# Graph attention: GpSimd's fills between gathers taken out

## The diff under test

The helper `space`, its tile and its semaphore go. The copy of the weights stays where it was, behind the second gather of each quad; the other three places between gathers are left empty. Nothing replaces the fills.

```diff
-                spacer = sb(ph, "spacer", [P, P], bf16)
...
-                consts, dve_ready, pool_go, block_s, spaced = s.many(5)
+                consts, dve_ready, pool_go, block_s = s.many(4)
...
-                        def space(n, u):
-
-                            wait(g, spaced, n * 3 * GQ + u // 4 * 3 + max(u % 4 - 1, 0))
-                            g.sem_inc(pool_go, 1)
-                            g.memset(spacer[:, :], 0.0).then_inc(spaced, 1)
-
...
-                                    if u % 4 != 1:
-                                        space(n, u)
-                                    elif not isinstance(m, int) or m >= 0:
+                                    if u % 4 == 1 and (not isinstance(m, int) or m >= 0):
                                         weights(m, w_par, quad)
```

## The program it belongs to

```python
src = jnp.concatenate([src0, ar])      # 100,000 edges and 6,250 loops
dst = jnp.concatenate([dst0, ar])
for l in range(L):                     # L = 2
    xn = _layernorm(h, ln1_g[l], ln1_b[l])
    q, k, v = ...                      # n x 8 heads x 32 each
    scores = jnp.einsum('ehd,ehd->eh', q[dst], k[src]) * scale
    m = jax.ops.segment_max(scores, dst, num_segments=n)
    ex = jnp.exp(scores - m[dst])
    z = jax.ops.segment_sum(ex, dst, num_segments=n)
    attn = ex / z[dst]
    agg = jax.ops.segment_sum(attn[:, :, None] * v[src], dst, num_segments=n)
    ...
```

## Baseline

| what | value |
|---|---|
| median of 3 runs | 5020.22 us (5015.9 to 5023.49) |
| profiled execution, its own time | 5023.23 us |
| its span | 5021.5 us |
| busy: GpSimd / TensorE / VectorE / ScalarE | 3750.0 (75%) / 3661.3 (73%) / 3651.9 (73%) / 2130.1 us (42%) |
| gathers (L872) | x1760, 1787.1 us busy, 333.6 us idle before them, of it 163.1 put down to the fill and 152.6 to issue |
| fills (L852) | x1320, 292.3 us busy, mean 221 ns |
| copies of the weights (L845) | x440, 127.5 us busy, mean 290 ns, 70.5 us idle before them |
| gather, from issue to landing | median 3.6 us, longest 6.9 us |

### Profiler output for the unedited kernel

How to read it: one execution, slowest core, us unless ns; L and a number is a source line. 1 busy time by engine, 2 the same in 40 slices (tenths; PEclk the granted TensorE clock), 3 DMA queues, 4 the chain that set the end, 5 groups by cost and what they waited for, 6 DMA issues and landing times. The chain is left out here.

```text
span 5021.5 us, 86568 instructions
## 1 busy us (share of the span) xinstructions
PE 3661.3 (73%) x17590; PEld 2903.7 (58%) x17591; DVE 3651.9 (73%) x9884; ACT 2130.1 (42%) x5069; POOL 3750.0 (75%) x4715
## 2 busy tenths in 40 slices
PE   1596777777777688888685777777777677777759
PEld 0344555555555477887443555555555466667646
DVE  3586898988888766666475898988998644444458
ACT  0112565565556433333113565665656333333312
POOL 2215888888888467777787888888888288888857
PEclk9898999999999989999896999999999888888879
DMA  3356666666666456676576666666666366666657
GB/s 109 116 194 201 198 198 199 197 196 191 195 200 195 122 127 130 140 144 139 110 156 175 199 199 197 196 196 190 200 198 196 93 126 128 126 126 128 126 151 231
DMA packets 664333, 833.97 MB, mean 166 GB/s; under 512 B 138349, under 2 KB 504361, under 8 KB 664013
## 3 DMA queue, kind: packets, MB, share of 16 engines
q0 software_dynamic: 261248, 480.06, 40.8%
q1 hardware_dynamic: 369907, 322.55, 21.0%
q10 hardware_dynamic: 32860, 28.05, 2.0%
HBM read 749.33 MB, written 130.59 MB: 175 GB/s over the span
## 5 line engine op out<-in xcount | busy, mean ns | idle before, releaser
L872 POOL DMA_INDIRECT kv<-kv_scratch,src_u x1760 | 1787.1, 1015 | 333.6 <-POOL spacer L852 163.1
L1143 PE MATMUL sum_p<-msg,hot_s 128*128 128x273 f32 x3520 | 964.0, 416 | 687.1 <-issue 402.3
L1331 POOL DMA_INDIRECT sum_scratch<-ysum,dest x700 | 1099.2, 1570 | 280.6 <-issue 175.9
L1143 PEld LDWEIGHTS sum_p<-msg,hot_s 128*128 128x128 f32 x3520 | 645.2, 195 | 946.2 <-issue 579.1
L1131 PE MATMUL qe<-sums,hot_q 128*128 x3520 | 869.5, 391 | 70.8 <-ACT hot_q L903 52.5
L1131 PEld LDWEIGHTS qe<-sums,hot_q 128*128 128x128 f32 x3520 | 681.1, 196 | 194.5 <-issue 78.3
L912 ACT ACTIVATE hot_s<-iota_f,ndrel_u 128x128 f32<-128x128 f32 x1760 | 559.6, 391 | 239.1 <-PE sum_p L1143 238.6
L1009 DVE SCALAR_TENSOR_TENSOR sums<-sums,keep,sum_p 128x273 f32 x880 | 434.5, 494 | 264.1 <-PE sum_p L1143 261.5
L983 DVE TENSOR_TENSOR prod<-qe,kv 128x1024 f32<-128x1024 f32 x440 | 536.1, 1218 | 61.3 <-DMA kv<-kv_scratch,src_u 52.9
L998 DVE TENSOR_TENSOR msg<-kv,turned 128x1024 f32<-128x1024 f32 x440 | 533.5, 1213 | 7.2 <-issue 4.4
L990 DVE TENSOR_REDUCE S<-prod 128x32 f32<-128x1024 f32 x440 | 534.8, 1215 | 0.6
(11 more groups left out here) (249 smaller groups left out, 5243.9 us busy)
## 6 DMA issues: line engine op xcount, KB each, us to landing
drow<-drel_scratch SPq DMA_DIRECT2D x220, 256.0 KB
ea<-in_edge_attr SPq DMA_DIRECT2D x100, 512.0 KB
srow<-in_src_rows SPq DMA_DIRECT2D x100, 512.0 KB
kv<-kv_scratch,src_u POOLq DMA_INDIRECT x1760, 3.6
kv_scratch<-res SPq DMA_DIRECT2D x100, 256.0 KB, 2.1
hin<-h_scratch SPq DMA_DIRECT2D x154, 128.0 KB, 3.7
h_scratch<-res SPq DMA_DIRECT2D x150, 128.0 KB, 1.7
masks<-mask_scratch SPq DMA_DIRECT2D x110, 128.2 KB
```

The source lines that it names most:

```text
L872: g.indirect_dma_start(out=kv[:, slot, :], out_offset=None, in_=KVd, in_offset=bass.IndirectOffsetOnAxis(ap=src_u[:, par, u:u + 1], axis=0 ...
L1143: ins = pe.matmul(sum_p[i][:, 0:XW], hot_s[:, q % 2, 2 * i + u, :], msg[:, q % 2, 2 * i + u, :], start=(u == 0), stop=(u == 1))
L1331: g.indirect_dma_start(out=sum_d[r], out_offset=bass.IndirectOffsetOnAxis(ap=dest[:, k, j:j + 1], axis=0), in_=ysum[:, k, j, :], in_offset ...
```

## Timing with the edit

Change in run time: -2.8%.

| | before | after |
|---|---|---|
| median | 5019.88 us (8 runs, 5014.78 to 5024.34) | 4877.05 us (8 runs, 4870.65 to 4879.48) |
| span of the profiled execution | 5021.5 us | 4877.3 us |
| from the first to the last gather of an attention stage | 1264.9 and 1262.0 us | 1189.0 and 1188.8 us |
| GpSimd busy | 3750.0 us (75%) | 3451.8 us (71%) |

The ratio is 0.9716, 95% interval 0.9705 to 0.9726: 143 us less. The two attention stages shrink by 75.9 and 73.2 us, 149 us together, and the rest of the kernel takes some 5 us more. (The stretch between the two attention stages is 9 us longer, the one behind the second 3 us shorter; no run shows why.) The kernel is faster, and by much more than the 83 us that were forecast; 4,877 us lies under the range of 4,900 to 5,035 us.

What follows compares the result with a forecast made beforehand. GpSimd's row of gathers was taken to bound the attention stages, VectorE close behind; 1,320 removed fills give about 99 us, less some 15 us for VectorE waits, about 83 us: 4,937 us, range 4,900 to 5,035 us.

Steps and rivals of the forecast that it cites:

- GpSimd sets the pace: Attention stages: GpSimd's gathers, fills and copies hardly ever wait; 5.66 us a quad, 2,491 of roughly 2,530 us.
- A gap gives 0.07 to 0.08 us, 1,320 of them 99 us: Between gathers in the attention stages: without a fill the step is 1.32 us against 1.39 us, about 99 us saved.
- the prediction's own quads, 5.66 and 5.42 us: GpSimd's time for four gathers in the attention stages: 5.66 us with fills, forecast as 3 x 1.315 + 1.47 = 5.42 us without.
- I take off 15 us for VectorE's thinner slack: Attention stages: VectorE, already 90% busy, would bring waits that take some 15 us off the saving.
- In an unbroken row of four the gathers grow: Attention stages, strongest case against: gathers grow to 1.15 us, step 1.45 us, kernel about 5,100 us; chance of slower 0.11.

## Review

### Why the prediction was right in its direction and wrong in its size

**Main cause.** In the attention stages everything goes at the pace of GpSimd's row of gathers. Taking the fills out shortened the step from one gather to the next from about 1.40 to 1.31 us, 1,320 times. It also took away the chained waits (each fill waited for the fill before it) that had laid bare 20 stops of GpSimd's sequencer, the part that reads the program ahead of the engine. The kernel went from 5019.88 to 4877.05 us, 143 us. In the trace the steps account for about 110 us (0.086, 0.081 and 0.084 us at some 440 steps each), the stops for 28 us (20 steps of 2.81 us that became plain ones), single longer steps and the step with the copy for some 11 us, and outside the two stages about 5 us were lost. Against the forecast of 83 us that is 28 us for the stops, 11 for the larger step, 11 for the single steps and 15 for a deduction that did not come, less those 5: 60 us.

**"GpSimd sets the pace."** Right. With one fill per quad (four gathers) put back the kernel took 4915.79 us, 0.978 of its time before, against 0.9716 with no fill: 0.64% or 32 us for 440 fills, and 36 us in the steps that held them. VectorE's idle time before its adds of the sums to the node table fell from 264.1 to 137.8 us: it was being fed late.

**"A gap gives 0.07 to 0.08 us, 1,320 of them 99 us."** The mechanism was right (a gather behind a gather keeps a gap of 0.30 us, so a fill never cost its 0.22 us plus 0.17 us), but the term was small by about 11 us. The steps without a fill were forecast well: 1.315 us, against 1.303, 1.332 and 1.306 us measured for the three of a quad. The steps with a fill were put too short: at 1.39 us, where their medians are 1.389, 1.413 and 1.390 us. And the 99 us took 0.075 us a step from a single pair at the start of a stage; the prediction's own quads, 5.66 and 5.42 us, would have given 440 x 0.24 = 106 us. With the fills shrunk to 128x1 the step was 1.303 us as well: 0.12 us of fill and 0.19 us of gap take the place of the 0.30 us, so that floor is the gather's own.

**The step that was missing.** The sum held nothing for a stop of the sequencer. At every 84th gather it takes 2.62 us instead of the usual 0.54 us before it goes on. Its lead is the time from preparing a gather to that gather's start on the engine. With each fill waiting for the one before, the lead at these gathers was 1.41 us and the stop cost 1.42 us; without fills the lead there is 3.43 us and the stop costs nothing, though it is still there. With all the fills kept at full size and only their wait moved four fills back, the lead was 3.18 us in the median of all gathers (1.43 us before), the stop out of sight and the kernel 33 us faster (4992.64 against 5025.35 us). With fills of 128x1 and the old wait, steps were as short as without fills, but the stops were still in sight, and the kernel took 4912.91 us. So it was the waits that laid the stops bare, and not the fills. The page before had a hint: 333.6 us of idle time before 1,760 gathers is 0.19 us each, where the gap is 0.17 us, and 152.6 us of it were "issue". The prediction's own sum had one as well: 110 periods of 22.6 us make 2,491 us, and the two stages last 2,527 us from first to last gather. Of the 36 us between them 28 are the stops. The prediction did not ask where this surplus lay.

**"I take off 15 us for VectorE's thinner slack."** Wrong; nothing came off. VectorE is busy 94% of a stretch in mid-stage, some 20.4 of the 21.6 us of a period, and GpSimd still runs gather to gather at 1.30 us. The trace after the change names VectorE as what a gather waited for 16 times, 4.0 us in all, and none of these gaps is longer than the usual 0.31 us. The likely reason, which no run here tested, is that the ring holds three periods of gathers, so that GpSimd needs VectorE's buffers long after they came free.

**"In an unbroken row of four the gathers grow."** They didn't: 1,008 ns in the mean, 1,015 before. The gather of 1.15 us that this was read from was an exception: gathers behind a copy have a median of 1.03 us before and after. VectorE went from 90% to 94% busy in mid-stage and the other gathers kept their 1.00 to 1.01 us. The Trainium skill, "SBUF — State Buffer", section "SBUF: two separate sides", says that VectorE in a two-port mode keeps GpSimd from writing the descriptors of its transfers. It also says, under "Who interferes with whom", that tensor_tensor has no such mode, and that tensor_reduce can't run in one on this chip. VectorE's three costliest groups here are of these two kinds (536.1, 534.8 and 533.5 us of TENSOR_TENSOR and TENSOR_REDUCE after the change), and the trace agrees: the gathers did not grow.

**What stays open.** Why the sequencer stops every 84 gathers. The stops go by the number of gathers: the distance is 84 in straight code and in the loop, though a period has 16 gathers, and with all, one third or none of the fills. Nor does any run explain the long step into the loop's second turn, which shrank in the same way. The Trainium skill, "DMA: Bandwidth & Descriptors", section "SWDGE vs HWDGE vs iDMA", says that GpSimd writes the descriptors of its transfers into rings in a part of SBUF set aside for them. Whether the stop has to do with such a ring, no run here shows.

### What to carry to other kernels

An instruction between two transfers of a queue that paces the kernel costs the growth of the step, not its duration: measure the step with and without it where both occur. And look at the wait that comes with it: a wait for the instruction just before takes away the sequencer's lead, and any hiccup of the sequencer then lands on the engine; let such a wait look a few instructions back, with as many buffers. Before trusting a sum of medians, compare it with the sum of all the steps: a few long ones at a fixed distance are a term of their own.

### What the runs showed of the hardware

- GpSimd's sequencer takes 2.62 us instead of 0.54 us before it goes on at the 114th gather of each attention stage and at every 84th after it, in all five kernels (once it was 2.94 us).
- A gather that follows a gather starts 0.30 us after its end, one that follows a fill of 0.22 us or a copy of 0.29 us starts 0.17 us after that, and one that follows a fill of 0.12 us starts 0.19 us after it: 0.12 + 0.19 us is the same floor of about 0.30 us.
- The sequencer's lead over the engine had a median of 2.9 to 3.2 us where no fill waited for the one just before it, and of 1.4 us where each did. At every visible stop the gather started 2.82 us behind its MOVE; where the lead came to more than that, no stop was to be seen.
